# Reordering the shared PSUM ring and resetting the planner's step lengths in a one-core transformer block

**Profile.** One profiled execution on the slowest core, in us unless ns is written; L12 is line 12 of the kernel. 1 busy time (PEld: TensorE's weight loads), 2 busy tenths in 40 slices (PEclk: granted clock), 3 DMA queues, 4 the chain that ended last, 5 costly groups with the idle time before them and its releaser, 6 DMA issues.

```text
span 4336.9 us, 86593 instructions
## 1 busy us (share of the span) xinstructions
PE 3949.7 (91%) x32320; PEld 3373.7 (78%) x32320; DVE 3495.9 (81%) x9116; ACT 2261.7 (52%) x4861; POOL 747.2 (17%) x872
## 2 busy tenths in 40 slices
PE   5399999999999999999999999999999999999998
PEld 5287777888877887777887777887777887777886
DVE  6488888887878887878887888888888888888887
ACT  2655545555545555545555545555545555545552
POOL 0011212111112111112111112111112111112111
PEclk7589999999989998989999999999999999999999
DMA  5311222211222211222211222211222211222212
GB/s 175 108 51 53 75 76 72 65 53 52 79 76 72 65 55 50 79 76 72 65 55 50 78 77 72 68 49 52 79 76 72 72 51 56 69 76 72 60 59 72
DMA packets 187296, 301.83 MB, mean 70 GB/s; under 512 B 20554, under 2 KB 114208, under 8 KB 186112
## 3 DMA queue, kind: packets, MB, share of 16 engines
q1 hardware_dynamic: 186880, 296.30, 23.1%
HBM read 269.80 MB, written 26.42 MB: 68 GB/s over the span
## 4 chain that ended last, share of the span: by engine, by line
PE 47%; DVE 26%; issue 7%; DMA 7%; ACT 6%; SPq 5%; POOL 2%; DVEq 0%; ACTq 0%
PE pf L919 21%; DVE basis L1273 8%; PE pf L897 8%; DVE corr L1169 5%; DVE probs L1157 4%; SPq L683 4%; PE po L834 4%; DVE mask L1268 3%; PE pt L819 3%; PE pf L750 3%; POOL val L1407 2%; DMA q_kept<-q_split 2%; DMA k_kept<-k_split 2%; ACT idx L1065 2%; PE ps L767 1%
## 5 line engine op out<-in xcount | busy, mean ns | idle before, releaser
L919 PE MATMUL pf<-basis,w_sb 128*128 128x273 f16 x10240 | 1380.7, 293 | 8.4 <-DVE basis L1273 8.4
L919 PEld LDWEIGHTS pf<-basis,w_sb 128*128 128x128 f16 x10240 | 1033.9, 102 | 260.1 <-DVE basis L1273 9.6
L897 PE MATMUL pf<-basis,w_sb 128*128 128x273 f16 x9216 | 1204.5, 282 | 2.8 <-DVE basis L1273 2.8
L1273 DVE TENSOR_TENSOR basis<-mask,val 128x1092 f16<-128x1092 f16 (+1 forms) x1792 | 1074.7, 618 | 48.5
L897 PEld LDWEIGHTS pf<-basis,w_sb 128*128 128x128 f16 x9216 | 905.7, 102 | 169.5 <-issue 3.0
L1407 POOL TENSOR_TENSOR val<-vtmp,val 128x546 f16<-128x546 f32 x384 | 472.4, 1253 | 1547.8 <-ACT val L1071 1546.5
L1028 ACT ACTIVATE pT_sb<-pt 91x384 f32<-91x384 f32 (+1 forms) x832 | 394.4, 474 | 486.2 <-PE pt L819 482.5
L834 PEld LDWEIGHTS po<-v,pT_sb 91*128 91x128 f32 x4608 | 612.1, 201 | 14.7 <-ACT pT_sb L1028 4.2
L1020 ACT ACTIVATE probs<-probs,nmax 128x273 f32<-128x273 f32 (+1 forms) x832 | 424.8, 518 | 380.1 <-DVE nmax L1157 374.3
L1268 DVE TENSOR_SCALAR mask<-idx 128x546 f16<-128x546 f16 (+1 forms) x1536 | 426.6, 292 | 224.0 <-PE pf L919 171.3
L834 PE MATMUL po<-v,pT_sb 91*128 91x17 f32 x4608 | 601.0, 257 | 2.7 <-ACT pT_sb L1028 2.0
(11 more groups left out here) (134 smaller groups left out, 3710.8 us busy)
## 6 DMA issues: line engine op xcount, KB each, us to landing
w_sb<-w_split SPq DMA_DIRECT2D x512, 384.0 KB, 3.1
x_sb<-xT SPq DMA_DIRECT2D x32, 588.0 KB, 3.8
q<-q_kept SPq DMA_DIRECT2D x256, 51.2 KB, 2.3
k<-k_kept SPq DMA_DIRECT2D x256, 51.2 KB, 2.3
w_sb<-w SPq DMA_DIRECT2D x32, 384.0 KB, 3.8
q_kept<-q_split SPq DMA_DIRECT2D x32, 204.8 KB, 2.8
k_kept<-k_split SPq DMA_DIRECT2D x32, 204.8 KB, 2.9
out<-hres SPq DMA_DIRECT2D x32, 204.8 KB
```

Of the source, the lines that this page charges most:

```text
L897: mm = nc.tensor.matmul(hidden_bank(i, b)[:, 0:N], w, x, start=(c == 0 and n_ == 0), stop=(c == 23 and n_ == 2))
L919: mm = nc.tensor.matmul(out_banks(i)[m][:, 0:N], w, x, start=first_mm, stop=last_mm)
L1273: op = ve.tensor_tensor(e[:, :, to], mk[:, to].unsqueeze(1).broadcast_to(list(v2.shape)), v2, ALU.mult)
```

**Old kernel.**

| what | before |
|---|---|
| median of 3 runs | 4328.93 us (4328.09 to 4333.16) |
| profiled execution | 4338.68 us, span 4336.9 us |
| PE busy | 3949.7 us (91% of the span) |
| DVE busy | 3495.9 us (81%) |
| ACT busy | 2261.7 us (52%) |
| POOL busy | 747.2 us (17%) |
| chain that ended last | PE 47%, DVE 26%, issue 7%, DMA 7%, ACT 6%, SP queue 5%, POOL 2% |
| mean granted PE clock | 0.936 of full speed |

**Task.**

```python
h = concat([patches(x) @ tok_W.T + tok_b, txt], axis=1)   # (32, 273, 192)
y = layernorm(h)
q, k, v = split_heads(y @ qkv_w.T); q = q * scale
attn = softmax(q @ k.T + take_along_axis(q @ rpe_w, rp_bucket))
h = h + (attn @ v) @ proj_w.T + proj_b
def kan_layer(x, w):                                      # w: (Dout, Din, 16)
    return einsum('ndk,odk->no', bspline_basis(x), w)
h = h + kan_layer(kan_layer(layernorm(h), w1), w2)
```

**Modification.** The ring now begins with q and k of the next image, and `oT` and `proj` of the current image come behind them. Because q and k are now the first jobs, the first three jobs wait for the attention tiles that used their banks last. In the host's plan the urgencies, the patience of ACT and several step lengths are set anew, and the loads of q and k are planned one DMA latency after their stores. The arithmetic and the DMAs stay as they are; only the order of steps and these waits differ.

```diff
@@ -56,11 +56,12 @@
 ATT_TILES = 2 * (2 * HG + 1)
 HOP = 0.2
 
-URGENCY = {kind: 20 for kind in ("q", "k", "v", "qs", "qst", "qld", "kst", "kld", "look", "hi", "scores", "fix", "corr", "pT", "pv")}
-URGENCY.update({kind: 50 for kind in ("norm", "oT", "proj", "ln", "lnb", "zT")})
-URGENCY.update({"tok": 40, "yT": 40, "prep": 130, "hidden": 20})
-
-PATIENCE = {"act": 0.1}
+URGENCY = {kind: 60 for kind in ("q", "k", "v", "qs", "qst", "qld", "kst", "kld", "look", "hi")}
+URGENCY.update({kind: 10 for kind in ("scores", "fix", "corr", "pT", "pv", "prep")})
+URGENCY.update({kind: 70 for kind in ("norm", "oT", "proj", "ln", "lnb", "zT")})
+URGENCY.update({"tok": 40, "yT": 40, "hidden": 40, "res": 20, "ffn_out": 20})
+
+PATIENCE = {"act": 0.2}
 S_BUF = 3
 E_BUF = 12
 SLOTS = (12, 16, 16)
@@ -120,7 +121,7 @@
 
 
 
-RING = [(kind, t) for kind, n in (("oT", 3), ("proj", NT), ("q", 2), ("k", 2), ("v", NT), ("zT", NT)) for t in range(n)]
+RING = [(kind, t) for kind, n in (("q", 2), ("k", 2), ("oT", 3), ("proj", NT), ("v", NT), ("zT", NT)) for t in range(n)]
 JOBS_OF = {"oT": 3, "proj": NT, "q": 2, "k": 2, "v": NT, "zT": NT}
 EVAC_BY = {"oT": "act", "proj": "dve", "q": "dve", "k": "dve", "v": "act", "zT": "act"}
 PRE_JOBS = [job for job in RING if job[0] in ("q", "k", "v")]
@@ -182,11 +183,13 @@
         p = i - 1 if step in PRE_JOBS else i
         ring = ring_of(p < B - 1, p >= 0)
         j = ring.index(step)
-        before = None
         if j >= 3:
             kind = ring[j - 3]
             before = (EVAC_BY[kind[0]], p + 1 if kind in PRE_JOBS else p, kind)
-        add("pe", i, step, us, before, *needs)
+        else:
+            before = ("act", p, ("pT", ATT_TILES - 1)) if j == 2 else ("dve", p, ("scores", ATT_TILES - 2 + j))
+        add("pe", i, step, us, before, ("pe", p, ("scores", ATT_TILES - 1)), ("pe", p, ("pv", ATT_TILES - 1)) if step[0] == "v" else None,
+            *needs)
         if step[0] in ("q", "k"):
             add("act", i, ("hi", *step), 0.45, ("pe", i, step), ("dve", 0, ("qkscale", 0)))
             add("dve", i, step, evac_us, ("act", i, ("hi", *step)), ("sp", i - 1, (step[0] + "st", 0)))
@@ -210,9 +213,9 @@
                 job(i, (kind, n), us, evac_us, ("act", i, ("yT", NT - 1)))
         for kind in ("q", "k"):
             add("sp", i, (kind + "st", 0), 0.4, ("dve", i, (kind, 1)))
-            add("sp", i, (kind + "ld", 0), 3.0, ("sp", i, (kind + "st", 0)), ("sp", i, (kind + "st", 0)))
+            add("sp", i, (kind + "ld", 0), 3.8, ("sp", i, (kind + "st", 0)), ("sp", i, (kind + "st", 0)))
         for n in range(2):
-            add("pool", i, ("qs", n), 0.7, ("sp", i, ("qld", 0)))
+            add("pool", i, ("qs", n), 1.3, ("sp", i, ("qld", 0)))
 
     def front(i):
         add("pool", i, ("hb", 0), 1.6, ("pool", i - 1, ("keep", 0)), ("dve", i - 1, ("lnb", 1)),
@@ -226,10 +229,10 @@
                 add("act", i, ("look", 0), 0.5, ("pe", i, ("look", 0)))
             add("pe", i, ("scores", u), 0.4 if skip else 0.15, ("dve", i, ("scores", u - 2)) if u >= 2 else None,
                 ("pe", i, ("look", 0)))
-            add("act", i, ("corr", u), 0.4, ("act", i, ("look", 0)), ("dve", i, ("scores", u - 4)) if u >= 4 else None)
+            add("act", i, ("corr", u), 0.45, ("act", i, ("look", 0)), ("dve", i, ("scores", u - 4)) if u >= 4 else None)
             if not skip:
-                add("dve", i, ("fix", u), 0.65, ("act", i, ("corr", u)))
-            add("dve", i, ("scores", u), 0.45, ("act", i, ("corr", u)), ("pe", i, ("scores", u)),
+                add("dve", i, ("fix", u), 0.8, ("act", i, ("corr", u)))
+            add("dve", i, ("scores", u), 0.6, ("act", i, ("corr", u)), ("pe", i, ("scores", u)),
                 None if skip else ("dve", i, ("fix", u)), ("pe", i, ("pT", u - S_BUF)) if u >= S_BUF else None)
             add("act", i, ("scores", u), 0.5, ("dve", i, ("scores", u)))
             add("pe", i, ("pT", u), 0.4, ("act", i, ("scores", u)), ("act", i, ("pT", u - 1)) if u else None)
@@ -356,7 +359,9 @@
             follows[n].append(k)
 
     def hop(n, k):
-        return DMA_HOP if n[0] == "sp" and k[0] != "sp" else HOP if n[0] != k[0] else 0.0
+        if n[0] == "sp":
+            return DMA_HOP if k[0] != "sp" or n[2][0] in ("qst", "kst") and k[2][0] in ("qld", "kld") else 0.0
+        return HOP if n[0] != k[0] else 0.0
 
     missing = {k: len(needs) for k, needs in before.items()}
     order = [k for k in t if not missing[k]]
@@ -593,6 +598,10 @@
             if j >= 3:
                 before = jobs[j - 3]
                 wait_job(eng, p + 1 if before in PRE_JOBS else p, before)
+            elif j < 2:
+                wait(eng, s_max, (p + 1) * ATT_TILES - 1 + j)
+            else:
+                wait(eng, s_ptc, (p + 1) * ATT_TILES)
 
         def ring_bank(img, job):
             p = img - 1 if job in PRE_JOBS else img
```

**Predicted.** PE, busy for 91% of the span, was taken as the bound, so its stops count. At most 165 + 60 = 225 us could be saved (4104 us); about half, 115 us, was credited, giving 4215 us, range 4110 to 4350 us.

**Outcome.** Change in run time: -4.8%.

The changed kernel takes 4121.02 us (4116.76 to 4125.58, 4 runs) against 4331.05 us before (4328.09 to 4340.27, 4 runs): ratio 0.9516, 95% interval 0.9497 to 0.9534, so 210 us or 4.8% less. The profiled execution has a span of 4123.8 us, 213.1 us less than before. First the head of the page after: the span, and busy time, share of the span and instructions of each engine.

A forecast was written before the change was run, and what follows sets the result against it.

The forecast's parts named there:

- The stop for the reloaded k goes: At the first attention step PE waits 28 times for the reloaded k, 164.8 us in all; the change attacks this.
- It is a stop by order: At the first attention step PE does not lack work: 30 second-layer KAN matmuls run right behind the 5.9 us stop.
- The slow pace behind the stop: The 30 KAN matmuls behind each stop take 5.75 us instead of 3.6 us: about 2.1 us more, 60 us over 28 images.
- At most 225 us, the stop and the slow pace together: Upper bound of the saving around the first attention step: 165 + 60 = 225 us, which would give 4104 us.
- I credit about half, 115 us: Expected saving: matmuls moved ahead of attention are missing inside it, where PE already waits 73.3 us for score evictions.
- The reload starts earlier: q and k leave the ring earlier, so their reload itself starts earlier; no separate size given.
- The way to the other side, a late token projection that makes all else slide: Output projection, layer norm and next attention slide back, 3 us in each of 32 images: near 4425 us; slower: chance 0.20.

**Why the prediction was right in direction and too small.**

The time of 4121.0 us lay within the stated 4110 to 4350 us, near its lower end; 210 us were gained where 115 us had been credited.

**The main cause.** In every image q and k go to DRAM and come back, then the first attention step runs, and DVE and ACT need time for the first tiles. Before, PE stood still ahead of that step until the reloaded k had landed, and ran at a low clock behind it; after, it does neither. Around that step (20 us ahead to 25 us behind) PE lost 5.4 us per image to idling and slow pace instead of 11.4 us, and its work stayed at 116 us per image. The period fell from 129.7 to 123.2 us (by 6.55 us), which over 31 periods is 203 of the 210 us. On the page: the idle time of PE fell by 107.4 us, and its busy time, for the same 32320 matmuls, by 105.7 us. What filled the stretch are KAN matmuls: before, 170 of them stood between the last k and the sixth attention tile (4.2 per us), after, 400 (6.3 per us). That the loss went is measured; that this filling is what removed it is argued from the kernels below, and not shown by a run that changes it alone.

**The stop for the reloaded k goes: right.** The prediction put the largest loss at the wait of PE for k, 164.8 us; it measured 7.8 us after, one wait in the first image. But three waits cost 134.6 us after (first output transpose 55.7, first-layer KAN matmuls 52.0, second k 26.9), so the net of all idling was 107.4 us.

**"It is a stop by order": not the whole of it.** PE had matmuls behind the stop, but hardly any loaded weights for them. With four KAN steps put ahead of the attention step on PE alone, the kernel took 4488.7 us (ratio 1.0377), with 194.2 us of waits for weights: their loads stood behind the reload of k on SP. With three of those loads moved as well, it took 4325.1 us (0.9987), nothing gained; but the moved loads delayed the reloads, and the attention step came 18.6 us behind the last k and not 15.5 us. What a change of order alone would give there stays open.

**The slow pace behind the stop: right, and too small.** It was priced at 60 us from one image, where 30 matmuls took 5.75 instead of 3.6 us. PE's busy time fell by 105.7 us. The low clock reached further than those 30 matmuls: around the first attention step the slow pace cost 4.0 us per image and not 2.1 us (1.4 us after), and in the image before that one PE was granted half its clock some 18 us behind the step (stretch, its length, busy engines, granted PE clock, DMA share, GB/s):

```profile
1919.50:1932.50 13.00, 13.00 (x64) 10.60 (x62) 7.25 (x26) 5.26 (x14) 0.00 (x0) 0.50 0.11 32
```

**At most 225 us, the stop and the slow pace together: near, and partly by luck.** The 210 us measured come close to that bound, but as another sum: the pace gave 45.7 us more than priced, and other waits took back 49.6 us of the 157.0 us by which the stop shrank.

**"I credit about half, 115 us": the step that failed.** The reason given was that matmuls moved ahead of attention are missing inside it. Where steps are only moved across the first attention step, that was so: in a kernel whose attention urgencies alone were lowered, four steps moved ahead cut the stop from 180.2 to 87.5 us and raised the wait for score evictions from 26.7 to 129.1 us (the time went from 0.9757 to 0.9902 of before; the weight loads moved with them also made the attention step 1.6 us later). But the change does not move work across the attention step; it leaves more work on both sides of it, 90 KAN matmuls ahead instead of 70 and 310 behind instead of 90 or 100. So the wait for score evictions fell too, from 73.3 to 34.3 us, 31.1 us of that in one early wait. The term of 115 us measured 210 us.

**"The reload starts earlier": right, but not shown to be what helps.** The matmuls of q began 7.5 us ahead of the last attention product, where before they began 24.8 us behind it, and the attention step came 18.0 us behind that product instead of 44.5 us. From the last k to the attention step it took longer, 18.3 us and not 15.5 us, but that time is filled: besides the KAN matmuls, the output transposes and the projection now stand in it. A kernel in which q began 28.1 us behind the last attention product was as fast (next point).

**The way to the other side, a late token projection that makes all else slide: did not happen, and its price was wrong.** The token projection began 26.1 us ahead of the output transposes. With it held behind the last attention product in the plan, the output transposes did slide, to 34.4 us behind that product instead of 4.2 us, and the kernel still took 4122.9 us (0.9473 of before). The slide had been priced at 3 us per image.

**Rivals.** The new ring alone took 4190.0 us (0.9680), all but the new ring 4188.0 us (0.9684), the lower attention urgencies alone 4247.1 us (0.9757) although the wait for k stayed at 180.2 us. So no single part of the diff is the cause; after each, PE lost less time near the attention step. With four steps put from ahead of that step to behind it, the changed kernel took 4250.6 us, 130 us more: PE waited for k again (47.5 us), and from the attention step to the sixth tile it took 51.0 us instead of 45.1 us, so there PE's own work sets the time and a stop is a loss.

**What stays open.** The number of matmuls in the stretch does not rank the kernels strictly: the one with the held token projection had 220 in a shorter stretch (37.9 us from the last k to tile six, against 63.4 us; 5.8 per us against 6.3) and was as fast as the changed one. In every kernel that gained, the token projection stood 21 us or more ahead of the output transposes (2.7 us before), and no run put it back there; that it does not suffice, the lowered attention urgencies with a delayed reload show, at 4338.2 us (1.0027). No run took the new step lengths apart from the new urgencies.

**What to carry to other kernels.**

Where a fixed stream runs into a latency (a store and reload, then the start of a chain on other engines), take the stretch as one: count the independent work from its beginning until the chain flows, and bring work in from elsewhere. Moving it ahead within the stretch gained nothing in four kernels here; in one of them the weights were missing, and in three the loads moved along also delayed the reload, so what moving alone is worth stays open. Before moving compute ahead of a wait, see whether its loads stand behind that wait in the issuing queue; and do not put a load that waits for compute in front of a reload on the critical path. Look at busy time as well as idle time: here half of the gain lay in busy time, with the granted clock up from 0.936 to 0.969.

**What the runs showed of the hardware.**

The low clock behind a stop cost time of the same order as the stop: before, around the first attention step, PE idled for 7.4 us per image and lost 4.0 us to slow pace. PE was busy for 1.39 of 6.5 us, and in the next 6.5 us, fully busy, it was granted 0.64 of 2.4 GHz on average, part of it at the lower level of 1.2 GHz; later it was back at 1.00. In the changed kernel the same stretch shows 1.00 throughout, and the mean rose from 0.936 to 0.969. The Trainium skill, "TensorE: Matmul & The Clock Gate", Part 1, says that the clock is throttled by default and that activity releases it; these rows agree.

The issuing queue of SP holds all that stands behind a waiting load: with one weight load between the store and the reload of q, waiting for a KAN step of PE, the reload began 5.8 us behind the store, not 2.8 us. With two more loads ahead of the reload of k, the attention step came 19.2 us behind the last k, not 15.5 us. The Trainium skill, "DMA: Bandwidth & Descriptors", "Anatomy of one DMA — SWDGE (gpsimd) path", says that DMA engines do not wait on semaphores and that any such wait happens on the issuing sequencer; this trace agrees.
